# Experts of a mixture layer: inputs weighted by routing, or outputs weighted on VectorE

**Trace summary.** One profiled execution on the slowest core, in us unless ns is written; L12 is line 12 of the kernel. 1 busy time (PEld: TensorE's weight loads), 2 busy tenths in 40 slices (PEclk: granted clock), 3 DMA queues, 4 the chain that ended last, 5 costly groups with the idle time before them and its releaser, 6 DMA issues.

```text
span 57.7 us, 988 instructions; the slowest of 8 cores (56.1 to 57.7 us)
## 1 busy us (share of the span) xinstructions
PE 47.3 (82%) x360; PEld 31.1 (54%) x360; DVE 29.6 (51%) x88; ACT 24.7 (43%) x54; POOL 15.2 (26%) x32
## 2 busy tenths in 40 slices
PE   3997299999999699999689996695959999999000
PEld 1365175865897466585234443461429779996000
DVE  0030058689518656141999777103453996554530
ACT  4500447624733203410659869242024959673000
POOL 6960007890000376810000000000060495000300
PEclk9999999999999999999999999999999999999996
DMA  0596999899999933999999999886000000000002
GB/s 0 138 77 148 348 331 321 252 262 295 287 281 194 178 69 25 137 117 127 128 135 196 151 170 159 139 159 131 9 0 0 0 6 0 11 0 0 0 0 80
DMA packets 4747, 7.30 MB, mean 127 GB/s; under 512 B 311, under 2 KB 3108, under 8 KB 4614
## 3 DMA queue, kind: packets, MB, share of 16 engines
q0 software_dynamic: 2336, 2.88, 36.6%
q1 hardware_dynamic: 2406, 4.35, 27.8%
HBM read 10.01 MB, written 0.11 MB: 175 GB/s over the span
## 4 chain that ended last, share of the span: by engine, by line
PE 48%; issue 14%; DVE 12%; DMA 10%; POOL 5%; ACT 5%; POOLq 1%; SPq 1%; DVEq 0%
DMA wk<-in_w_k 10%; PE bank L693 8%; PE bank L856 5%; DVE uc L596 5%; POOL xs L328 5%; PE bank L757 5%; PE bank L818 5%; PE bank L737 3%; PE bank L701 3%; PE bank L747 3%; PE bank L872 3%; PE bank L895 2%; ACT pr L397 2%; PE bank L729 2%; PE bank L782 2%
## 5 line engine op out<-in xcount | busy, mean ns | idle before, releaser
L298 POOL TENSOR_TENSOR rstds<-var_eps,neg_half 112x1 f32<-112x1 f32 x4 | 2.3, 566 | 30.9 <-DVE var_eps L557 30.9
L397 ACT ACTIVATE pr<-uc,shift_col 125x448 f32<-125x448 f32 (+1 forms) x8 | 6.6, 851 | 4.5 <-DVE uc L596 4.5
L596 DVE SCALAR_TENSOR_TENSOR uc<-bank,bound 125x448 f32<-125x448 f32 x12 | 6.8, 617 | 2.0 <-PE bank L856 1.9
L856 PE MATMUL bank<-qz,kT 64*125 64x448 f32 x24 | 5.9, 576 | 0.7 <-DVE uc L596 0.7
L713 PE MATMUL bank<-zeros 128*128 128x512 bf16 x13 | 4.9, 495 | 0.9 <-POOL zeros L266 0.9
L456 ACT ACTIVATE hr<-bank 128x336 bf16<-128x336 f32 x8 | 3.4, 453 | 1.0 <-PE bank L693 0.9
L872 PEld LDWEIGHTS bank<-pr,va 125*32 125x32 f32 x96 | 2.1, 109 | 3.0 <-issue 2.3
L872 PE MATMUL bank<-pr,va 125*32 125x112 f32 x96 | 3.5, 265 | 0.0
L328 POOL TENSOR_SCALAR xs<-x,ssel 112x256 bf16<-112x256 f32 x3 | 2.9, 959 | 2.5 <-DVE ssel L651 2.5
L856 PEld LDWEIGHTS bank<-qz,kT 64*125 64x125 f32 x24 | 2.0, 182 | 2.7 <-issue 1.4
L693 PE MATMUL bank<-xsT,wu 128*128 128x112 bf16 x48 | 3.3, 212 | 0.0
(11 more groups left out here) (143 smaller groups left out, 97.8 us busy)
## 6 DMA issues: line engine op xcount, KB each, us to landing
wu<-in_w_up POOLq DMA_DIRECT2D x1, 1056.0 KB, 12.3
wd<-in_w_down POOLq DMA_DIRECT2D x1, 1024.0 KB, 16.9
wk<-in_w_k SPq DMA_DIRECT2D x3, 256.0 KB, 5.7
wq<-in_w_q SPq DMA_DIRECT2D x2, 256.0 KB, 7.4
wv<-in_w_v SPq DMA_DIRECT2D x1, 512.0 KB, 6.6
wo<-in_w_o SPq DMA_DIRECT2D x2, 256.0 KB, 9.5
sd<-in_sh_down SPq DMA_DIRECT2D x1, 384.0 KB, 12.6
wdl<-in_w_down_last POOLq DMA_DIRECT2D x1, 384.0 KB, 18.1
```

Of the source, the lines that this page charges most:

```text
L397: nc.scalar.activation(pr[u][:, halves], uc[u][:, halves], ACT.Exp, bias=shift_col[0:KP, :], scale=0.25).then_inc(b_exp, 1)
L596: nc.vector.scalar_tensor_tensor(out=uc[u][:, half], in0=tiled(bank[score_at[u % 2] + half][0:KP, 0:W], HG), scalar=-CLIP, in1=bound[:, kt ...
L856: last = nc.tensor.matmul(bank[score_at[u % 2] + half][0:KP, 0:W], kT[rows, t, kt * KP:(kt + 1) * KP], qz[rows, t, :, :], start=True, stop ...
```

**Timings so far.**

| what | value |
|---|---|
| time, 3 runs | 59.3 us median (59.18 to 60.15) |
| the profiled execution | 59.6 us, span on its slowest core 57.7 us |
| busy on that core | PE 47.3 us (82%), DVE 29.6, ACT 24.7, POOL 15.2 |
| chain that ended last | PE 48%, issue 14%, DVE 12%, DMA 10%, POOL 5%, ACT 5% |
| 45.50 to 48.60 us | PE 3.04 busy, DVE 2.80, ACT 2.44, POOL 2.85 |
| 48.60 to 53.40 us | PE 4.77 busy, DVE 2.45, ACT 2.90, POOL 0 |

**Computes.**

```python
scores = sigmoid(xf @ gate_w.T)
_, sel = top_k(scores + expert_bias, 2)
routed_in = xf[token_ids] * scores_sorted[:, None]
h = masked_grouped_mm(routed_in.astype(bf16), w_up.astype(bf16), onehot)
h = square(relu(h.astype(bf16)))
routed_out = masked_grouped_mm(h.astype(bf16), w_down.astype(bf16), onehot)
shared_out = square(relu(xf @ shared_w_up.T)) @ shared_w_down.T
out = sum of the two routed_out of each token + shared_out
x = layernorm(x + out)
```

**Change tried.** The centred, transposed tokens are rounded to bf16 once (`zcb`), and all ups read them. The token's squared factor, `weight = ssel * rs_square * ssel`, is applied on DVE to each expert's output: with a positive factor, square(relu(f*h)) is f*f*square(relu(h)). Each expert's down goes to one of three PSUM banks, and DVE adds it to a running sum in SBUF. The scaled copies, their transposes, the copies back and the identity product are gone. TensorE does three ups before the shared expert.

```diff
 VectorE
             nc.vector.tensor_scalar(x2[:, :], zc[:, :], rstds[2][:, 0:1], None, ALU.mult).then_inc(x2_ready, 1)
+            dve.wait_ge(zcT_ready, 1)
+            nc.vector.tensor_copy(zcb[:, :, :], zcT[:, :, :]).then_inc(e_in, 1)
...
+            nc.vector.scalar_tensor_tensor(out=weight[:, :], in0=ssel[:, :], scalar=rs_square[:, 0:1], in1=ssel[:, :],
+                                           op0=ALU.mult, op1=ALU.mult).then_inc(g_route, 1)
...
-            for e in (0, 1, 3):
-                weighted(e)
-            turned(1)
-            weighted(5)
-            nc.vector.scalar_tensor_tensor(out=xsh[:, :], in0=bank[1][0:S, 0:C], scalar=rs_square[:, 0:1], in1=x2[:, :],
-                                           op0=ALU.mult, op1=ALU.add).then_inc(s_out, 1)
-            turned(3)
-            squared(0)
-            turned(5)
-            squared(1)
-            squared(2)
-            turned(7)
-            for e in range(3, E):
-                squared(e)
-            dve.wait_ge(e_down, 1)
-            statistics(3, bank[5][0:S, 0:C])
-            normalise(3, yo[:, :], bank[5][0:S, 0:C], y_ready)
+            def shared_added():
+                dve.wait_ge(s_down, 1)
+                dve.wait_ge(x2_ready, 1)
+                nc.vector.scalar_tensor_tensor(out=total[0][:, :], in0=bank[1][0:S, 0:C], scalar=rs_square[:, 0:1],
+                                               in1=x2[:, :], op0=ALU.mult, op1=ALU.add).then_inc(e_sum, 1)
+            def expert_added(e):
+                dve.wait_ge(g_route, 8)
+                dve.wait_ge(e_down, e + 1)
+                dve.wait_ge(e_sum, e + 1)
+                nc.vector.scalar_tensor_tensor(out=total[(e + 1) % 2][:, :], in0=expert_bank[e % 3][0:S, 0:C],
+                                               scalar=weight[:, e:e + 1], in1=total[e % 2][:, :], op0=ALU.mult,
+                                               op1=ALU.add).then_inc(e_sum, 1)
+            for e in range(4):
+                squared(e)
+            shared_added()
+            for e in range(4, E):
+                expert_added(e - 4)
+                squared(e)
+            for e in range(E - 4, E):
+                expert_added(e)
+            dve.wait_ge(e_sum, E + 1)
+            statistics(3, total[E % 2][:, :])
+            normalise(3, yo[:, :], total[E % 2][:, :], y_ready)
 ScalarE
+            for e in range(3):
+                rectified(e)
             for ht in range(HT):
                 shared_relu(ht)
                 shared_square(ht)
-            weighted(2)
-            turned(0)
-            turned(2)
-            rectified(0)
-            rectified(1)
-            turned(4)
-            rectified(2)
-            rectified(3)
-            turned(6)
-            for e in range(4, E):
+            for e in range(3, E):
                 rectified(e)
 TensorE
+            def up(e):
+                if e in UP_PARTS:
+                    pe.wait_ge(l_up[UP_PARTS.index(e)], 16)
+                if e == 3:
+                    pe.wait_ge(s_relu, HT)
+                if e > 3:
+                    pe.wait_ge(e_relu, e - 2)
+                for ht in range(HT):
+                    last = product(up_bank[e % 3][:, ht * S:(ht + 1) * S], lambda t: wu[:, e, t, ht * P:(ht + 1) * P],
+                                   lambda t: zcb[:, t, :])
+                last.then_inc(e_up, 1)
+            def shared_up(ht):
+                pe.wait_ge(e_relu, ht + 1)
                 product(hidden_bank[ht][:, 0:S], lambda t: su[:, t, ht * P:(ht + 1) * P],
                         lambda t: zcT[:, t, :]).then_inc(s_mm, 1)
+            def down(e):
+                pe.wait_ge(e_sq, e + 1)
                 if e >= 3:
+                    pe.wait_ge(e_sum, e - 1)
                 for ht in range(HT):
...
+                    last = nc.tensor.matmul(expert_bank[e % 3][0:S, 0:C], lhs, rhs, start=ht == 0, stop=ht == HT - 1)
+                last.then_inc(e_down, 1)
+            pe.wait_ge(e_in, 1)
             up(0)
             up(1)
             up(2)
+            for ht in range(HT):
+                shared_up(ht)
+            up(3)
+            for ht in range(HT - 1):
+                shared_down(ht)
+            shared_down(HT - 1).then_inc(s_down, 1)
             down(0)
+            up(4)
             down(1)
+            up(5)
+            down(2)
+            up(6)
+            down(3)
+            up(7)
+            for e in range(4, E):
                 down(e)
```

More of the change, by code:

```diff
@@ L42 @@
 UP_PARTS = (0, 2, E)
-XS = [(0, 1, 3, 5), (2,), (4, 6, 7)]
 S_BLK = 0
@@ L111, in program @@
         unused = sb("unused", [P, 1])
-        identb = sb("identb", [P, P], BF16)
         th = sb("th", [S, NQK])
@@ L150, in program @@
         zcT = sb("zcT", [P, CT, S])
+        zcb = sb("zcb", [P, CT, S], BF16)
         rs_half = sb("rs_half", [S, 1])
         x2 = sb("x2", [S, C])
-        xsh = sb("xsh", [S, C])
         rs_square = sb("rs_square", [S, 1])
@@ L163, in program @@
         ssel = sb("ssel", [S, E])
-        xs = sb("xs", [S, E, C], BF16)
-        xsT = sb("xsT", [P, E, CT, S], BF16)
+        weight = sb("weight", [S, E])
+        total = [sb(f"total{n}", [S, C]) for n in range(2)]
         hsr = sb("hsr", [P, HT, S])
@@ L174, in program @@
         score_at = [6, 3]
-        up_bank = [bank[0], bank[6], bank[1]]
-        turn_bank = [bank[2], bank[7], bank[4], bank[3]]
+        up_bank = [bank[0], bank[3], bank[4]]
         hidden_bank = [bank[0], bank[3], bank[4]]
+        expert_bank = [bank[5], bank[6], bank[2]]
         gated_bank = [bank[0], bank[6], bank[2]]
@@ L188, in program @@
         l_k, l_k2, l_up, l_rows = sems("l_k", 2), sem("l_k2"), sems("l_up", 2), sem("l_rows")
-        c_ones, c_va, c_pad, c_o1g, c_wmean, c_o1c, c_identb, c_masked, c_bound = (
-            sem("c_ones"), sem("c_va"), sem("c_pad"), sem("c_o1g"), sem("c_wmean"),
-            sem("c_o1c"), sem("c_identb"), sem("c_masked"), sem("c_bound"))
+        c_ones, c_va, c_pad, c_o1g, c_wmean, c_o1c, c_masked, c_bound = (
+            sem("c_ones"), sem("c_va"), sem("c_pad"), sem("c_o1g"), sem("c_wmean"), sem("c_o1c"), sem("c_masked"),
+            sem("c_bound"))
         c_zeros, c_bh, c_bl, c_x_bk, c_wid, c_x_bo, c_x1b = (
@@ L216, in program @@
             sem("s_down"), sem("s_out"))
-        e_xs, e_turn, e_xsT = sems("e_xs", 3), sem("e_turn"), sems("e_xsT", 2)
-        e_up, e_relu, e_sq, e_down = sem("e_up"), sem("e_relu"), sem("e_sq"), sem("e_down")
+        e_in, e_up, e_relu, e_sq, e_down, e_sum = (
+            sem("e_in"), sem("e_up"), sem("e_relu"), sem("e_sq"), sem("e_down"), sem("e_sum"))
         def tiled(ap, n):
@@ L224, in heads @@
             return ap.rearrange("p (h d) -> p h d", d=D)
-        def turn_tile(e):
-            return turn_bank[e % 4][:, 0:CT * S // 2].bitcast(BF16).rearrange("p (t s) -> p t s", t=CT)
         def halved(u):
@@ L276, in _ @@
             pool.wait_ge(l_first, 16)
-            nc.gpsimd.tensor_scalar(identb[:, :], ident, 1.0, None, ALU.mult).then_inc(c_identb, 1)
             pool.wait_ge(c_bh_v, 1)
-            pool.wait_ge(c_identb, 1)
+            pool.wait_ge(c_pad, 2)
             nc.gpsimd.tensor_tensor(br1[LOW:ROWS1, R1_V:R1_END], raw1[LOW:ROWS1, R1_V:R1_END],
@@ L323, in _ @@
             nc.gpsimd.tensor_tensor(rs_square[:, :], rstds[2][:, :], rstds[2][:, :], ALU.mult).then_inc(g_square, 1)
[L325 to L328, removed]
             rstd(3)
@@ L438, in shared_square, with rectified @@
                 nc.scalar.activation(hs2[:, ht, :], hsr[:, ht, :], ACT.Square).then_inc(s_sq, 1)
+            def rectified(e):
+                act.wait_ge(e_up, e + 1)
+                nc.scalar.activation(hr[:, e], tiled(up_bank[e % 3][:, 0:HT * S], HT), ACT.Relu).then_inc(e_relu, 1)
+            for e in range(3):
+                rectified(e)
             for ht in range(HT):
@@ L654, in _ @@
             dve.wait_ge(g_route, 7)
[L656 to L661, removed]
+            dve.wait_ge(g_square, 1)
+            nc.vector.scalar_tensor_tensor(out=weight[:, :], in0=ssel[:, :], scalar=rs_square[:, 0:1], in1=ssel[:, :],
+                                           op0=ALU.mult, op1=ALU.mult).then_inc(g_route, 1)
             def squared(e):
@@ L665, in squared @@
                 nc.vector.tensor_tensor(h2[:, e], hr[:, e], hr[:, e], ALU.mult).then_inc(e_sq, 1)
-            for e in (0, 1, 3):
-                weighted(e)
-            turned(1)
-            weighted(5)
-            dve.wait_ge(s_down, 1)
-            dve.wait_ge(g_square, 1)
-            nc.vector.scalar_tensor_tensor(out=xsh[:, :], in0=bank[1][0:S, 0:C], scalar=rs_square[:, 0:1], in1=x2[:, :],
-                                           op0=ALU.mult, op1=ALU.add).then_inc(s_out, 1)
-            turned(3)
-            squared(0)
-            turned(5)
-            squared(1)
-            squared(2)
-            turned(7)
-            for e in range(3, E):
-                squared(e)
```

(41 more changed lines are left out.)

**Predicted.** TensorE bounds the kernel before, DVE's adds the changed one: they end at 54.4, 0.9 to 1.0 us later than 53.4; the last norm gives back 0.13, net about plus 0.8. Predicted 60.1 us, range 59.4 to 60.8.

**Effect.** The edit cost 1.4% of the run time.

The changed kernel took 60.47 us (median of 4 runs, 60.23 to 63.18), the kernel before beside it 59.41 us: ratio 1.0136, 95% interval 1.0075 to 1.0197, or 0.8 us on 59.4. A second measurement, later, gave 1.0194 (1.009 to 1.0297). The forecast was 60.1 us and plus 0.8.

The account below looks back on a forecast made before the run.

Parts of the forecast that it names:

- TensorE bounds the kernel before: From gate product to end of experts' sum: TensorE full, downs from 48.57 at its pace until the statistics at 53.41.
- The first down comes no earlier: Down 0, behind three ups and the shared expert on TensorE: start at 48.5 to 48.6, though its squares are ready by 46.1.
- DVE becomes the limit: After down 0: DVE gets the shared sum, done at 49.15, and eight adds of 0.47; TensorE needs 0.63 per up and down.
- A pair of add and square takes 0.80 us: First four adds on DVE, squares of about 0.33 between them, hardly overlapping: four pairs at 0.80, from 49.15 to 52.35.
- A lone dependent add takes 0.51: Last four adds on DVE, each waiting for the one before: about 0.51 apart, from 52.35 to 54.4.
- 54.4 for the end of the adds: End of the experts' sum on DVE, after four pairs and four lone adds: 0.9 to 1.0 us later than 53.4.
- The last norm gains 0.13 from reading SBUF: Last normalisation: 0.54 us from PSUM before, 0.41 from SBUF in an earlier norm, so minus 0.13.
- The other side: Eight adds on DVE: at 0.37 each and the shared path a little earlier, they save 0.8 us; time 59.2, not slower.
- The far side: First pairs of add and square on DVE: each also waits for the up and relu ahead, 0.95 a pair; time 60.7.

**Why the prediction was right.**

Main cause, shown: the experts' outputs are summed on VectorE, and its adds end much later than TensorE's accumulation did. From the first add to the last statistics they and the squares between them take 5.01 us, and the first add cannot start before the shared expert, put behind three experts on TensorE, is done. With the adds left out and the downs accumulating in PSUM again, the stretch from the tokens' scaling to the last statistics fell from 11.51 to 10.34 us; with the shared expert moved to the front it fell to 10.50, while first add to statistics stayed at 5.03. The kernel before takes 10.71. The change costs 0.80 us there and wins 0.13 in the last norm: 0.67 us, against 0.8 us measured (ratio 1.0136, 1.0075 to 1.0197).

The stretch in three parts shows where (us; down 0 and down 4 are the products with the second weights, `w_down`, of the first and the fifth expert, by the start of their matmuls):

| kernel | scaling to down 0 | down 0 to down 4 | down 4 to statistics |
|---|---|---|---|
| before | 6.01 | 3.01 | 1.69 |
| changed | 5.68 | 2.51 | 3.32 |
| changed, sum in PSUM again | 5.68 | 2.95 | 1.72 |
| changed, shared expert first | 4.65 | 2.51 | 3.34 |

TensorE gains 0.33 and 0.50 us up to down 4, and the tail of adds behind it loses 1.63.

Point by point:

- TensorE bounds the kernel before here. Right: it was busy 4.77 of 4.80 us, and the last statistics waited for its last matmul.
- The first down comes no earlier, as the shared expert is now in front of it. Missed by a little: it comes 0.33 us earlier, counted from the tokens' scaling (5.68 against 6.01 us). The prediction's 48.5 to 48.6 met 48.49, but in a run whose timeline stood 0.11 later, and it was set beside a weight load where the matmul was meant. Two sizes cancelled as well: TensorE's wait for the shared relu, which the prediction named, was 0.42 us, where its terms leave 0.2 to 0.3 for it, and the shared downs took 1.35 (47.14 to 48.49), where it put 1.64.
- DVE becomes the limit, with the shared sum done at 49.15. It was done at 49.17, and each add took 0.48, for 0.47 predicted. The limit is right for the end, where only adds are left. In the four pairs before, TensorE's up and down came 0.63 us apart, hardly faster than DVE's pairs, and the record does not separate the two.
- A pair of add and square takes 0.80 us, hardly overlapping. Mis-sized: 0.66 (four pairs in 2.65 us). A square does not need the add ahead of it and can start 0.40 us after it (51.32 and 51.72), before the add's 0.48 us are over, and the next add follows 0.24 later. This made the forecast 0.55 us too late.
- A lone dependent add takes 0.51. Mis-sized the other way: 0.62, and 2.33 us for the four instead of 2.05. The first add also began 0.16 later than put, as its waits come behind the shared sum. The errors partly cancel (0.55 too much, 0.28 and 0.16 too little), so that 54.4 for the end of the adds met 54.29 in part by luck; counted from the tokens' scaling the forecast was 0.22 too late.
- The last norm gains 0.13 from reading SBUF. It took 0.41 us, for 0.54 before. Right.
- The other side, adds at 0.37 us, saving 0.8: by the prediction's own periods it would be nearer 1.0 (four pairs 0.10 shorter, four lone adds 0.14). Independent adds did start 0.39 us apart with two running sums, but an add that reads the one before it never did.
- The far side, pairs at 0.95 us that wait for the up and the relu: only the first square waited for its relu, by about 0.1 us. After that the relus ended just in time, 0.04 to 0.07 us before their squares began.

The work removed (eight scaled copies, sixteen transposes, eight copies back, the identity product) was on the path to the first down, and the change's own order on TensorE put most of that time back. With the shared expert in front, as in the kernel before, the first down came 4.65 us after the tokens' scaling, for 6.01 before: 1.36 us less. Three experts put ahead of the shared one gave 1.03 of that back. So with the sum in PSUM, the identity product back and the order of the change, the rest of it is worth only 0.37 us of the stretch, and a ratio of 0.9983 (0.9939 to 1.0027), no difference that whole times can show.

What stays open: beside the stretch, the change and its version with the shared expert first carry on average 0.2 and 0.5 us more than the kernel before outside the span of the slowest core, the first of them over two runs only; and with the shared expert first a stretch 0.21 us shorter than before still came out at 1.0059 (1.0006 to 1.0112) in whole time. Whether that version with fewer waits would beat the kernel before was not tried. Nor is it shown whether DVE or TensorE sets the pace of the first four pairs of add and square: they took 2.65 us with one wait less and with two independent running sums too.

**What to carry to other kernels.**

Moving a weight from the inputs to the outputs of a sum of products takes the sum away from TensorE's accumulation in PSUM and gives it to VectorE. Price such adds where nothing else runs any more: as long as TensorE still had ups to do, a pair of add and square came every 0.66 us, about as fast as TensorE's 0.63 for an up and a down. The loss is the tail, four dependent adds of 0.62 us, and 3.32 us instead of 1.69 from the fifth down to the statistics. Price the tail by the period of operations that read each other, not by busy time, and look for its earliest start; here everything in front of the first add on TensorE counted in full. When a shared branch feeds the first add, it goes first: that alone gave back 1.01 us of the stretch. And work taken off an engine shows only if the new order does not put something else in its place.

**What the runs showed of the hardware that was not expected.**

- VectorE's dependent operations: an add that reads the result of the last one started 0.13 to 0.14 us after its end when three semaphore waits stood before it, and 0.11 with two. With one wait it was 0.04, but for other operations (the add that joined two running sums, and the statistics). Independent adds started 0.39 us after the start of the last, inside its 0.48. Dependence and waits together made the difference between 0.39 and 0.62 for adds of 112x256 f32 with a PSUM input. The Trainium skill says in "VectorE: DVE Perf Modes", section "The DRAIN you can't avoid", that for eight copies a semaphore after each operation cost nothing extra. Its section "Rules for kernel authors" advises to minimise the count of operations and not semaphores. Against that, a third wait before each dependent add cost 0.03 us here.
- A stretch with next to no DMA in it (a share of 0.00 with the change, up to 0.02 before) repeated to 0.02 us on eight cores and on different chips, while the cores of a run reached it 1.2 to 5 us apart. For a change confined to the end of a kernel the stretch resolves what whole times (59.27 to 62.79 us for the kernel before on one chip) do not; it misses what lies outside it.
